# Expert and router biases in a freed row of their matrices instead of bias matmuls

## The diff under test

Channel 0 of a token is the negative sum of the others, so each matrix can do without its row 0 if that row is subtracted from all other rows. The matrices are loaded with their rows rolled by one, so that row 0 is the last row, on partition 127 of the second half. A broadcast load brings that row to all partitions (`ew_last`, `rw_last`); GpSimd subtracts it from the expert matrix in eight pieces and VectorE from the router's matrix; a small load then writes the bias into the freed last row. The token `xn1` gets a 257th column of ones, and the transposes take columns 1 to 256. The bias matmul, its rows and their splits, and the addition of the router's bias go; the maximum reads the logits from PSUM, and the second expert chunk, which overwrites them, waits for the index of the maximum. All slot lists are reordered; a few of their lines are shown.

```diff
     "sp": {
-        "x": ((0,),), "BC_rows": ((1, 5, 13, 18),),
-        "BC": ((2, 8, 14, 19), (3, 9, 15, 20), (4, 10, 16, 21), (6, 11, 17, 24)), "late": ((7,),),
-        "eb_rows": ((12,),), "store": ((22, 23, 25, 26, 27, 28, 29, 30),),
+        "x": ((0,),), "BC_rows": ((1, 7, 14, 17),),
+        "BC": ((2, 9, 15, 20), (3, 10, 16, 21), (5, 12, 18, 22), (8, 13, 19, 25)), "late": ((4,),),
+        "router_b": ((6,),), "expert_b": ((11,),), "store": ((23, 24, 26, 27, 28, 29, 30, 31),),
...
     "pool": {
-        "g_rstd": ((0, 1, 13, 42),), "du": ((2, 19, 34, 80),),
-        "dBu": ((3, 21, 49, 82), (4, 22, 51, 85), (5, 23, 53, 88), (6, 25, 54, 90), (7, 28, 58, 93), (8, 29, 60, 96),
...
+        "experts_shift": ((0,), (1,), (2,), (8,), (13,), (16,), (18,), (28,)), "g_rstd": ((3, 7, 27, 38),),
+        "du": ((4, 24, 53, 87),),
+        "dBu": ((5, 29, 56, 92), (6, 30, 59, 94), (9, 31, 61, 97), (10, 33, 63, 102), (11, 34, 65, 103), (12, 36, 69,
...
     "act": {
-        "uth": ((0, 10, 41, 82),), "dtBC": ((1, 14, 44, 87),), "zn": ((2, 13, 32, 76),), "sp_abs": ((3, 18, 47, 91),),
-        "sp_pos": ((4, 17, 48, 92),), "sp_exp": ((5, 20, 50, 96),), "zth": ((6, 24, 51, 98),),
-        "sp_log": ((7, 22, 52, 103),),
...
+        "uth": ((0, 12, 39, 81),), "dtBC": ((1, 15, 44, 87),), "sp_abs": ((2, 19, 47, 92),),
+        "sp_pos": ((3, 18, 48, 90),), "sp_exp": ((4, 21, 54, 94),), "sp_log": ((5, 28, 66, 115),),
+        "zn": ((6, 14, 43, 50),),
...
     "dve": {
-        "experts_hi": ((0,), (1,), (2,), (4,), (5,), (10,), (17,), (18,)), "u": ((3, 23, 70, 133),),
-        "experts_lo": ((6,), (9,), (11,), (12,), (15,), (22,), (67,), (68,)), "g_stats": ((7, 8, 16, 94),),
-        "gate": ((13, 40, 85, 166),), "delta": ((14, 36, 88, 164),),
-        "scan": ((19, 57, 122, 207), (21, 61, 127, 214), (25, 65, 135, 221), (27, 72, 137, 225), (29, 76, 143, 231),
...
+        "u": ((0, 17, 65, 134),), "experts_hi": ((1,), (3,), (5,), (37,), (54,), (55,), (72,), (76,)),
+        "g_stats": ((2, 8, 13, 59),), "experts_lo": ((4,), (7,), (23,), (40,), (64,), (69,), (77,), (78,)),
+        "delta": ((6, 41, 106, 186),), "gate": ((9, 31, 97, 159),),
+        "scan": ((10, 53, 120, 208), (11, 58, 124, 213), (15, 62, 133, 223), (18, 68, 139, 226), (20, 71, 143, 234),
...
-        xn1 = sb("xn1", [P, D])
+        xn1 = sb("xn1", [P, D + 1])
...
             sp.dma_start(ew_raw[:, :], experts).then_inc(experts_in, 16)
+            sp.dma_start(ew_last[:, :], experts[P - 1:P, E * D:].to_broadcast([P, E * D])).then_inc(experts_in, 16)
...
-                    sp.dma_start(eb_raw[:, :], expert_b).then_inc(expert_b_in, 16)
-                if at("eb_rows") == 0:
-
-                    sp.wait_ge(bias_split, 2)
-                    sp.wait_ge(eb_cleared, 1)
-                    for k, part in enumerate((eb_hi, eb_lo)):
-                        sp.dma_start(eb_rows[k:k + 1, :].bitcast(F32), part[:, :].bitcast(F32)).then_inc(eb_rows_in, 16)
+                    sp.dma_start(rw_last[:, :], late[P - 1:P, at_router + E:at_router + H * E].to_broadcast([P, E])).then_inc(router_last_in, 16)
+                if at("expert_b") == 0:
+                    sp.wait_ge(experts_shifted, PIECES)
+                    sp.dma_start(ew_raw[P - 1:P, E * D:], expert_b).then_inc(expert_b_in, 16)
+                if at("router_b") == 0:
+                    sp.wait_ge(router_shifted, 1)
+                    sp.dma_start(rw_raw[P - 1:P, 1, :], late[P - 1:P, at_router + H * E:at_router + H * E + E]).then_inc(router_b_in, 16)
...
+            nc.gpsimd.memset(xn1[:, D:], 1.0)
...
+                for k in range(PIECES):
+                    if at("experts_shift", k) == 0:
+                        pool.wait_ge(experts_in, 32)
+                        nc.gpsimd.tensor_tensor(expert_piece(ew_raw, k), expert_piece(ew_raw, k), expert_piece(ew_last, k % (PIECES // H)),
+                                                ALU.subtract).then_inc(experts_shifted, 1)
...
-                dve.wait_ge(late_in, 16)
-                dve.wait_ge(expert_b_in, 16)
-                dve.wait_ge(zeroed, 1)
-                v.tensor_copy(ones2r[:, :], ones2[:, :])
-                router = halves(cst["router"])
-                v.tensor_copy(rw_hi[:, :, :], router).then_inc(router_split, 1)
-                v.tensor_copy(eb_hi[:, :], eb_raw[:, :]).then_inc(bias_split, 1)
+                dve.wait_ge(router_shifted, 1)
+                dve.wait_ge(router_b_in, 16)
+                v.tensor_copy(rw_hi[:, :, :], rw_raw[:, :, :]).then_inc(router_split, 1)
                 dve.wait_ge(router_split, 1)
-                v.tensor_tensor(rw_lo[:, :, :], router, rw_hi[:, :, :].bitcast(F32), ALU.subtract).then_inc(router_split, 1)
-                dve.wait_ge(bias_split, 1)
-                v.tensor_tensor(eb_lo[:, :], eb_raw[:, :], eb_hi[:, :].bitcast(F32), ALU.subtract).then_inc(bias_split, 1)
+                v.tensor_tensor(rw_lo[:, :, :], rw_raw[:, :, :], rw_hi[:, :, :].bitcast(F32), ALU.subtract).then_inc(router_split, 1)
...
+                if at("router_shift") == 0:
+                    dve.wait_ge(late_in, 16)
+                    dve.wait_ge(router_last_in, 16)
+                    v.tensor_tensor(rw_raw[:, :, :], halves(cst["router"]), rw_last[:, :].unsqueeze(1).to_broadcast([P, H, E]),
+                                    ALU.subtract).then_inc(router_shifted, 1)
...
                     if at("experts_hi", k) == 0:
-                        dve.wait_ge(experts_in, 16)
+                        dve.wait_ge(experts_shifted, k + 1)
+                        if k >= PIECES // H:
+                            dve.wait_ge(expert_b_in, 16)
                         v.tensor_copy(expert_piece(ew_hi_r, k), expert_piece(ew_raw, k)).then_inc(experts_hi, 1)
...
-                if (j := at("logit")) is not None:
-
+                if (j := at("top")) is not None:
                     wait(dve, logit_mm, j)
-                    v.tensor_tensor(logit[:, :], hE[0][:, D:D + E], cst["router_b"], ALU.add).then_inc(logit_done.sem, 1)
-                if (j := at("top")) is not None:
-                    wait(dve, logit_done, j)
-                    v.max(top[:, :], logit[:, :]).then_inc(top_done.sem, 1)
+                    wait(dve, topi_done, j - 1)
+                    v.max(top[:, :], hE[0][:, D:D + E]).then_inc(top_done.sem, 1)
...
-                    v.max_index(topi[:, :], top[:, :], logit[:, :]).then_inc(topi_done.sem, 1)
+                    v.max_index(topi[:, :], top[:, :], hE[0][:, D:D + E]).then_inc(topi_done.sem, 1)
...
-                    transposes_unit(hE[0], xn1).then_inc(xn1T_mm.sem, 1)
+                    transposes_unit(hE[0], xn1[:, 1:]).then_inc(xn1T_mm.sem, 1)
...
                     if c == 1:
-                        wait(pe, logit_done, j)
+                        wait(pe, topi_done, j)
...
-                            mm(bank[:, :], a[:, h], w[:, h, cols], h == 0 and n == 0, False)
-                    mm(bank[:, :], ones2r[:, :], eb_rows[:, cols], False, True).then_inc(expert_mm.sem, 1)
+                            i = mm(bank[:, :], a[:, h], w[:, h, cols], h == 0 and n == 0, h == H - 1 and n == 2)
+                    i.then_inc(expert_mm.sem, 1)
...
+    def rolled(m):
+        return np.concatenate([m[1:], m[:1]])
...
-        "experts": halves(a["L0_ffn_expert_w"].transpose(1, 0, 2).reshape(D, E * D)),
+        "experts": halves(rolled(a["L0_ffn_expert_w"].transpose(1, 0, 2).reshape(D, E * D))),
```

More of the change, by code:

```diff
@@ L66 @@
     "pool": {
-        "g_rstd": ((0, 1, 13, 42),), "du": ((2, 19, 34, 80),),
-        "dBu": ((3, 21, 49, 82), (4, 22, 51, 85), (5, 23, 53, 88), (6, 25, 54, 90), (7, 28, 58, 93), (8, 29, 60, 96),
[4 rows of a table removed]
-        "esum": ((38, 55, 75, 89, 106, 121, 131, 140), (41, 59, 77, 91, 109, 123, 132, 141)),
-        "yrms": ((47, 67, 84, 100, 120, 129, 137, 144),), "ynw": ((48, 66, 86, 99, 119, 130, 138, 143),),
-        "a_rstd": ((56, 72, 92, 108, 125, 135, 142, 146),), "b_rstd": ((62, 81, 102, 117, 133, 139, 145, 147),),
+        "experts_shift": ((0,), (1,), (2,), (8,), (13,), (16,), (18,), (28,)), "g_rstd": ((3, 7, 27, 38),),
@@ L76 @@
+        "du": ((4, 24, 53, 87),),
+        "dBu": ((5, 29, 56, 92), (6, 30, 59, 94), (9, 31, 61, 97), (10, 33, 63, 102), (11, 34, 65, 103), (12, 36, 69,
[4 rows of a table added]
+        "esum": ((48, 62, 79, 98, 110, 128, 139, 147), (49, 67, 83, 101, 115, 131, 140, 149)),
+        "ynw": ((55, 73, 91, 106, 124, 138, 144, 152),), "yrms": ((58, 74, 93, 109, 127, 137, 146, 150),),
+        "a_rstd": ((66, 82, 99, 119, 135, 145, 151, 154),), "b_rstd": ((71, 95, 116, 129, 141, 148, 153, 155),),
     },
     "act": {
-        "uth": ((0, 10, 41, 82),), "dtBC": ((1, 14, 44, 87),), "zn": ((2, 13, 32, 76),), "sp_abs": ((3, 18, 47, 91),),
@@ new lines @@
+        "sp_pos": ((3, 18, 48, 90),), "sp_exp": ((4, 21, 54, 94),), "sp_log": ((5, 28, 66, 115),),
[4 rows of a table added]
```

(95 more changed lines are left out.)

## What the kernel has to compute

```python
def _layernorm(x, axis=-1, eps=1e-05):
    m = jnp.mean(x, axis=axis, keepdims=True)
    v = jnp.var(x, axis=axis, keepdims=True)
    return (x - m) / jnp.sqrt(v + eps)
...
    logits = jnp.einsum('bsd,de->bse', x, router_w) + router_b
    topk_vals, topk_idx = jax.lax.top_k(logits, TOP_K)
    topk_w = jax.nn.softmax(topk_vals, axis=-1)
    full_w = jnp.sum(jax.nn.one_hot(topk_idx, E, dtype=x.dtype) * topk_w[..., None], axis=-2)
    xf = x.reshape(-1, D)
    h = jnp.einsum('td,edf->etf', xf, expert_w) + expert_b[:, None, :]
    expert_out = jax.nn.silu(h)
    combined = jnp.einsum('etf,te->tf', expert_out, full_w.reshape(-1, E)).reshape(B, S, D)
...
x = x + _L0_ffn_ref(_layernorm(x, axis=-1), L0_ffn_router_w, L0_ffn_router_b, L0_ffn_expert_w, L0_ffn_expert_b, ...)
```

## Baseline

| | |
|---|---|
| median of 3 runs | 266.43 us (263.47 to 266.81) |
| the profiled execution | 266.69 us, span 264.9 us |
| TensorE busy | 224.3 us (85% of the span) |
| VectorE busy | 208.6 us (79%) |
| ScalarE busy | 191.6 us (72%) |
| GpSimd busy | 173.8 us (66%) |
| the chain that ended last | ScalarE 26%, VectorE 25%, TensorE 21%, issue 15%, GpSimd 8%, DMA 3% |

### Its profile

One profiled execution on the slowest core, in us unless ns is written; L12 is line 12 of the kernel. 1 busy time (PEld: TensorE's weight loads), 2 busy tenths in 40 slices (PEclk: granted clock), 3 DMA queues, 4 the chain that ended last, 5 costly groups with the idle time before them and its releaser, 6 DMA issues.

```text
span 264.9 us, 4112 instructions
## 1 busy us (share of the span) xinstructions
PE 224.3 (85%) x1132; PEld 175.0 (66%) x1132; DVE 208.6 (79%) x432; ACT 191.6 (72%) x502; POOL 173.8 (66%) x239
## 2 busy tenths in 40 slices
PE   7755757365979787999989899999999999999884
PEld 5633535344848666786866778788878868877663
DVE  2156999899997899999999999999999554455322
ACT  2028859759478899899999999779987586773340
POOL 3013847677665699999969989899985565553400
PEclk9785877777775999999999999999999999999999
DMA  6919409990009440002810000006000000000101
GB/s 213 412 53 284 191 4 308 394 388 11 2 14 294 188 147 1 0 2 90 329 65 1 0 5 17 1 5 171 7 0 22 1 2 20 2 1 0 40 2 40
DMA packets 7526, 24.70 MB, mean 93 GB/s; under 512 B 1224, under 2 KB 2896, under 8 KB 7120
## 3 DMA queue, kind: packets, MB, share of 16 engines
q1 hardware_dynamic: 7504, 24.44, 26.0%
HBM read 23.24 MB, written 1.18 MB: 92 GB/s over the span
## 4 chain that ended last, share of the span: by engine, by line
ACT 26%; DVE 25%; PE 21%; issue 15%; POOL 8%; DMA 3%; DVEq 0%; POOLq 0%; ACTq 0%; SPq 0%
DVE dA L820 8%; ACT dA L624 7%; PE pP L937 5%; DVE hC L833 5%; PE hE L937 5%; ACT ew_raw L638 3%; PE dA L937 3%; DMA ctx<-ctxT 3%; PE pB L937 2%; ACT ew_raw L633 2%; ACT L584 2%; PE yT L1018 2%; POOL dBu L468 1%; PE pB L1025 1%; DVE ew_raw L758 1%
## 5 line engine op out<-in xcount | busy, mean ns | idle before, releaser
L468 POOL TENSOR_TENSOR dBu<-du,Brep 128x512 f32<-128x512 f32 x64 | 82.4, 1297 | 16.5 <-DVE dA L820 16.2
L820 DVE TENSOR_TENSOR_SCAN dA<-dA,dBu 128x512 f32<-128x512 f32 x64 | 77.6, 1219 | 1.6 <-ACT dA L624 1.2
L624 ACT ACTIVATE dA<-delta,negA_n 128x256 f32<-128x256 f32 (+1 forms) x128 | 55.1, 463 | 0.0
L1018 PE MATMUL yT<-early_sb,hC 128*128 128x128 f32 x256 | 43.3, 302 | 12.6 <-DVE hC L833 12.5
L1018 PEld LDWEIGHTS yT<-early_sb,hC 128*128 128x128 f32 x256 | 33.0, 154 | 22.9 <-DVE hC L833 17.2
L833 DVE TENSOR_TENSOR hC<-dA,Crep 128x512 f32<-128x512 f32 x64 | 43.2, 681 | 3.9 <-PE yT L1018 2.9
L638 ACT ACTIVATE ew_raw<-ew_raw,whalf 128x256 f32<-128x256 f32 x64 | 35.0, 593 | 6.2 <-POOL whalf L506 5.3
L758 DVE TENSOR_TENSOR ew_raw<-hE,ew_raw 128x512 f32<-128x512 f32 x32 | 21.9, 684 | 10.6 <-ACT ew_raw L638 10.2
L937 PE MATMUL hE<-ew_hi,xh 128*128 128x512 f32 x64 | 28.0, 437 | 1.3 <-DVE ew_raw L758 1.0
L937 PE MATMUL hE<-ew_lo,xh 128*128 128x512 f32 x64 | 25.7, 402 | 0.0
L937 PE MATMUL hE<-ew_hi,xl 128*128 128x512 f32 x64 | 25.6, 400 | 0.0
(11 more groups left out here) (184 smaller groups left out, 487.1 us busy)
## 6 DMA issues: line engine op xcount, KB each, us to landing
Brep<-BC_rows SPq DMA_DIRECT2D x16, 512.0 KB, 7.0
Crep<-BC_rows SPq DMA_DIRECT2D x16, 512.0 KB, 8.2
ew_raw<-experts SPq DMA_DIRECT2D x1, 2048.0 KB, 10.5
late_sb<-late SPq DMA_DIRECT2D x1, 1950.0 KB, 11.0
xin<-x SPq DMA_DIRECT2D x1, 1024.0 KB, 12.6
out<-xout SPq DMA_DIRECT2D x8, 128.0 KB, 1.9
early_sb<-early SPq DMA_DIRECT2D x1, 763.0 KB, 4.6
ctx<-ctxT SPq DMA_DIRECT2D x1, 512.0 KB, 6.9
```

The lines of the kernel that those rows point to most:

```text
L468: nc.gpsimd.tensor_tensor(dBu[:, n % 2], du[:, b % 2], rows(Brep, b, n).unsqueeze(1).to_broadcast([P, H, L]), ALU.mult).then_inc(dBu_done. ...
L624: i = fn(halves(dA[n % 2][:, :])[:, h, h:], delta[:, b % 2, h, h:], ACT.Exp, scale=negA_n[:, h * DS + n:h * DS + n + 1])
L820: v.tensor_tensor_scan(out=dA[n % 2][:, :], data0=dA[n % 2][:, :], data1=dBu[:, n % 2].rearrange("p h l -> p (h l)"), initial=0.0, op0=ALU ...
L1018: i = nc.tensor.matmul(halves(yT[:, :])[:, k, h * P:(h + 1) * P], hC[:, n % 2, h, k * P:(k + 1) * P], ident, is_transpose=True, start=Fals ...
```

## Measured

The edit cost 1.2% of the run time.

The changed kernel took 268.6 us (median of five runs, 266.68 to 270.24) against 266.43 us (263.47 to 266.81) before: a ratio of 1.0123, with a 95% interval of 1.0064 to 1.0182. It is slower by about 1%, where a small gain was forecast. The profiled execution is the shortest of its five (266.68 us, span 264.8 us), about as long as the one of before, so what follows compares stretches of the two traces and not their ends.

The account below looks back on a forecast made before the run. The prediction took VectorE to bound most of the batch phase and TensorE the tail. Gains of 2.8 and 1.5 us against about 2 us lost at the start gave 266.4 - 4.3 + 2 = 264 us, range 258 to 270 us.

Parts of the forecast that it names:

- The removed matmuls: TensorE: 32 bias matmuls, 7.4 us in all; only ten or twelve behind about 198 us count, gaining 2.3 to 2.8 us.
- The split's move: VectorE: about six of sixteen expert-matrix pieces leave the idle first 30 us, up to 4 us; half booked as loss.
- GpSimd's subtractions, the strongest rival: First two batches: GpSimd's 10.7 us delays scans nearly one for one, about 272 us; slower by over 2% given 0.13.
- The load of one megabyte ahead of x: Head: 4 us at 255 GB/s, largely hidden because the normalisation of x moves behind the softplus on ScalarE.
- The earlier first scan: Head: the prediction had no term for a gain here; it booked about 2 us lost at the start.
- The router's bias and the small splits: VectorE and the router's chain: some 1 to 2 us off by estimate, booked as a gain of 1.5 us.

## Afterwards

### Why the prediction was wrong

The main cause of the measured outcome: VectorE's split of the expert matrix into a high and a low part, which now has to follow the subtraction and the bias row, was moved from the head, where VectorE idles, into the stage of the scans, where it is busy 97% of the time (170.19 of 175.79 us). Five of its sixteen pieces instead of thirteen now stand ahead of the first scan, and its time in the stage went from 2.03 to 7.09 us. The split was put back into the head in a kernel of the new order without the subtraction and without the load of the bias row. With the late split that order took 268.55 us against 265.75 us for the kernel before beside it (ratio 1.0122); with the early split it took 266.07 us against 266.65 us (0.9986). So the place of the split is worth 3.4 us, all of the loss.

The forecast, 264 us from 266.4, booked 4.3 us of gain and 2 us of loss. The measured 268.6 us lie within its wide range (258 to 270 us) but on the other side of the kernel before. Point by point:

- **The removed matmuls, forecast at 2.3 to 2.8 us in the tail: wrong, and the first step that failed.** Left out of the kernel before, with nothing else changed, they saved 0.6 us of 265.75, which is not told from nothing (ratio 0.9939 to 1.0027). Put back into the changed kernel as work of the same size, they cost nothing that shows either (267.97 us, ratio 1.0091 to the kernel before beside it, against 1.0123 without them). In the traces the stretch behind the last scan is 0.7 us shorter without them, in either order (65.1 and 64.4 us, 64.5 and 63.8 us). The prediction took TensorE's 19.61 busy us of 20 for proof that it sets the pace, and that all that is taken off it is gained. But an expert chunk waits for a PSUM bank, and that for the chain of GpSimd's expert weights, ScalarE's two scalings (1.09 us) and VectorE's product (0.69 us); the shorter TensorE work ended in a wait of 0.56 us, and a unit's period fell from 14.51 to 14.31 us with 0.93 us of matmuls gone.
- **The split's move, forecast at up to 4 us and booked at half: the right mechanism, mis-sized, and the term that decides.** The prediction gave no reason for the half, and counted about six pieces where eight moved. VectorE got 5.1 us of them in the stage. Putting them back made the stage 3.3 us shorter and the kernel 3.4 us faster against the kernel before. In the old order the same move cost less: the stage grew by 2.5 us and the time from 266.65 to 266.95 us (ratio 1.0035, 1.0 to 1.007). There 2.8 us of VectorE's other work in the stage went away, and 0.5 to 1 us came back ahead of the first scan, in front of which the split had stood. So the price of the place is that of this order, and not a fixed one.
- **GpSimd's subtractions, the strongest rival (about 272 us): not so as they are placed.** Without them and the broadcast load of the row the kernel took 268.55 us (ratio 1.0122), with them 268.6 us (1.0123). GpSimd's waits for scans took up the difference: 21.3 us without them, 15.7 us with them. Their price is indirect: with all eight of them, the bias row and the split ahead of the first scan the kernel took 275.07 us against 265.39, since the row was there only at 35.1 us.
- **The load of one megabyte ahead of x, forecast as hidden: right.** Without it the first scan came no earlier (26.8 us, against 25.2 us in the changed kernel).
- **The earlier first scan, booked at nothing.** From ScalarE's first operation on the first batch to the first scan it is 13.9 to 15.3 us in four traces of the new order, 16.3 to 17.3 us in three of the old one. The softplus ahead of the normalisation of x is the likely reason, but no run moved it alone. With the tail, 1.3 us shorter in the changed kernel's trace, this is why the loss stayed at 1% though the stage of the scans is 6.5 us longer.
- **The router's bias and the small splits, booked at 1.5 us: the work is gone, its worth is not shown.** The eight additions had taken 1.2 us in all (156 ns each), six of them among the scans, and the small splits take 1.6 us after instead of 1.9 us. No run took this term alone.

Of the 4.6 us between forecast and measurement the matmuls are about 2.2 us (2.8 booked, 0.6 measured) and the split 1.4 us (2 booked, 3.4 measured). The last 1 us was not taken apart.

What stays open: with the split back in the head, the stage of the new order is still 172.2 us against 169.3 us, with 2.9 us more work of VectorE in it. The rows of the two traces name that work. One set of the statistics of x, which stood ahead of the first scan, stands behind it, and takes 1.9 us with its small operations. The four sums behind the attention (`x2`) there take 752 instead of 473 ns each (1.1 us), the six gaps between the two largest logits 679 instead of 553 ns (0.8 us), and one more weighted expert chunk falls into the stage (0.7 us). Against that some 1.7 us are gone, the router's additions above all. What of this costs time no run shows. Nor was a placement tried in which the rows of the second half are subtracted first, so that the bias row can be loaded earlier.

### What to carry to other kernels

A share of busy time near 100% doesn't say what a removal is worth: the engine works off a list in order, and what it no longer has to do becomes waiting as soon as its next buffer is freed by a chain of others. Look for that chain, and price a removal by leaving the work out alone. And when work gets a new prerequisite, price first where its consumer now lands: a few microseconds on an idle engine became as many on the engine without gaps, and that outweighed all that was removed. Last, read a lead of one trace against other traces: 2.3 of the 5.3 us by which the first scan seemed to come earlier were one execution's late start.

### What was not expected of the hardware

A cast of a 128x512 piece on VectorE takes 0.41 us alone, and up to 1.49 us when it comes while GpSimd works on SBUF. In the head of the kernel after, the first cast falls among the three subtractions that start at 15.08 us and take 3.90 us (VectorE, start and duration):

```profile
16.38 1.49 DVE L801 CAST ew_hi<-ew_raw 128x512 fp32r<-128x512 f32 x1 [2.73 <-POOL ew_raw L454]
...
18.92 0.41 DVE L801 CAST ew_hi<-ew_raw 128x512 fp32r<-128x512 f32 x1
```

The first took as long as the rest of the second subtraction (it ends near 17.7 us, at 1.3 us each) and part of a cast's own time; the other came as the third subtraction ended. Operations with two inputs in SBUF show the same: with eight subtractions in the head, `delta` took 1.75 us there; in the kernel before, its four took 0.69 us on average. The clearest case is the router's low part, of 16 columns: in the kernel before it meets a product of GpSimd and ends with it (first fence); where none ran beside it, in the kernel before with the late split, it took a seventh:

```profile
66.94 1.31 POOL L468 TENSOR_TENSOR dBu<-du,Brep 128x512 f32<-128x512 f32 x1 [0.59 <-DVE dA L820]
67.09 1.20 DVE L743 TENSOR_TENSOR rw_lo<-late_sb,rw_hi 128x16 fp32r<-128x16 f32 x1
```

```profile
66.10 0.18 DVE L782 TENSOR_TENSOR rw_lo<-late_sb,rw_hi 128x16 fp32r<-128x16 f32 x1
```

The Trainium skill, "SBUF — State Buffer", section "Who interferes with whom", says that a VectorE cast in a two-port mode and a GpSimd operation exclude each other, as do a VectorE operation with two SBUF inputs and a GpSimd operation that reads SBUF, and that the one that comes second is blocked until the other's instruction ends. These traces agree: 1.49 us against 0.41 us for the cast, 1.20 us against 0.18 us for the router's low part; in which mode the casts ran no row shows. So a split that is moved from a head with an idle GpSimd among GpSimd's work also gets longer: the eight casts took 2.8 us in the head alone (422 ns each, with the split put back and no subtraction beside it) and 5.4 us in the kernel after (683 ns each).
